# A DLRM tower on one core: ids by spreading or by a repeated read, and interactions in four parts

## What was changed

In the look-up stage the ids of only three tables (0, 1 and 2 of the eleven) are spread through PSUM, now in three banks and ahead of the first look-up. ScalarE widens those three. The turned ids are also stored to a scratch tensor in DRAM and read back by two DMAs that repeat them on all 128 partitions: tables 3 and 4, then 5 to 10. Which engine makes how many one-hot blocks changes: of 96, VectorE makes 71 and not 77. The turning of the dense features and of the first tile's gathered rows moves one table later. The last small table's copy into `xt` is cut in two, first the 128 samples of tile 0.

In the tile stage `interact` has four parts of 32 samples, each followed by a quarter of layer 1 of the tile before. VectorE places the third group of gathered rows before it copies the output of the tile before, and no longer after it. New semaphores (`ids_stored`, `ids_repeated`) are declared in a part of the diff that is left out.

```diff
@@ -28,6 +28,9 @@
     SLOTS = 28
     M = F - 1
     RB = 3
+    SPREAD = 3
+
+    REPEATS = [(3, 5), (5, 11)]
     TR = 125
     TB = 4
...
@@ -36,7 +39,7 @@
     K = len(small)
     tc_of = [tables[f].shape[0] // TR for f in small]
     TCM = max(tc_of)
-    by_vector = [6, 8, 6, 8, 8, 8, 7, 6, 7, 6, 7]
+    by_vector = [6, 7, 6, 7, 7, 8, 6, 6, 6, 6, 6]
     twos = [list(range(i, min(i + 2, K))) for i in range(0, K, 2)]
     assert all(small[two[-1]] - small[two[0]] == len(two) - 1 for two in twos)
...
@@ -87,8 +90,8 @@
         ids_sb = sb("ids_sb", [P, NT, T], I32)
         ids_f = sb("ids_f", [P, NT, K])
         ids_t = sb("ids_t", [K, B], F16)
-        pick = sb("pick", [K, K, TR], F16)
-        ids_wide = sb("ids_wide", [TR, K, B], F16)
+        pick = sb("pick", [K, SPREAD, TR], F16)
+        ids_wide = sb("ids_wide", [P, K, B], F16)
         table = sb("table", [TR, TB, TCM * D])
         table_hi = sb("table_hi", [TR, 2, TCM * D], F32R)
         table_lo = sb("table_lo", [TR, 2, TCM * D], F32R)
...
@@ -109,6 +112,7 @@
         w3 = sb("w3", [P, C2])
         b1 = sb("b1", [P, C1])
         b2 = sb("b2", [P, C2])
+        ids_by_table = nc.dram_tensor("ids_by_table", [K, B], F16, kind="Internal").ap()
         y = distance[0:1, 0, :].rearrange("o (p t) -> o p t", t=NT)
...
@@ -121,7 +125,7 @@
         h_bank = [h_both[:, 0:512], h_both[:, 512:1024]]
         t_bank = ps("t_bank")
         m_bank = ps("m_bank")
-        spread_bank = [m_bank, t_bank]
+        spread_bank = [m_bank, t_bank, x_bank[1]]
         gram = g_bank[:].rearrange("p (h x) -> p h x", h=2)[:, :, 0:16 * M].rearrange("p h (i f) -> p f h i", f=M)
         small_bank = [g_bank, h_both]
...
@@ -175,6 +181,12 @@
         y_ready = sem("y_ready")
         y_stored = sem("y_stored")
+        def wait_for_ids(eng, i):
+            if i < SPREAD:
+                eng.wait_ge(ids_wide_ready, i + 1)
+            else:
+                eng.wait_ge(ids_repeated[0 if i < REPEATS[0][1] else 1], 16)
+
         pair_loads = []
         for (f0, f1), at in zip(bundles, bundle_at):
...
@@ -197,11 +209,22 @@
                     sp.dma_start(table[a:b, i % TB, 0:n], by_row[a:b, :]).then_inc(table_loaded[i % TB], 16)
             sp.dma_start(ids_sb[:], ids.rearrange("(p t) f -> p t f", p=P)).then_inc(ids_loaded, 16)
+            def repeat_ids(k):
+                a, b = REPEATS[k]
+                ids_of = ids_by_table[a:b, :].rearrange("k b -> (k b)").rearrange("(o n) -> o n", o=1)
+                sp.dma_start(ids_wide[:, a:b, :].rearrange("p k b -> p (k b)"),
+                             ids_of.to_broadcast([P, (b - a) * B])).then_inc(ids_repeated[k], 16)
+
             load_table(0)
             load_table(1)
+            sp.wait_ge(ids_t_ready, 1)
+            sp.dma_start(ids_by_table[:], ids_t[:]).then_inc(ids_stored, 16)
+            load_table(2)
+            sp.wait_ge(ids_stored, 16)
+            repeat_ids(0)
             sp.dma_start(dense_sb[:], dense.rearrange("(p t) d -> p t d", p=P)).then_inc(dense_loaded, 16)
-            for i in range(2, TB):
-                load_table(i)
+            load_table(3)
+            repeat_ids(1)
             for i in range(TB, K):
                 sp.wait_ge(hi_ready, i - TB + 1)
...
@@ -254,15 +277,9 @@
                 mm.then_inc(ids_turned, 1)
                 pe.wait_ge(ids_t_ready, 1)
                 pe.wait_ge(pick_ready, 1)
-                for i in range(2):
-                    spread(i)
-
-            def spread(i):
-                if i >= 2:
-
-                    pe.wait_ge(ids_wide_ready, i - 1)
-                pe.matmul(spread_bank[i % 2][0:TR, 0:B], pick[:, i, :], ids_t[:], start=True,
-                          stop=True).then_inc(ids_spread, 1)
+                for i in range(SPREAD):
+                    pe.matmul(spread_bank[i][0:TR, 0:B], pick[:, i, :], ids_t[:], start=True,
+                              stop=True).then_inc(ids_spread, 1)
             def turn_dense():
                 pe.wait_ge(dense_loaded, 16)
...
@@ -298,6 +315,9 @@
                     pe.wait_ge(x_placed[n % 2], n // 2)
                 elif n == 0:
                     pe.wait_ge(dense_placed, 1)
+                elif n == 1:
+
+                    pe.wait_ge(ids_wide_ready, SPREAD)
                 for k, s in enumerate(groups[g]):
                     mm = pe.transpose(x_bank[n % 2][:, k * P:k * P + P], rows[:, t % RB, place_of[s], :], ident[:])
                 mm.then_inc(x_turned, 1)
...
@@ -311,19 +331,18 @@
                 else:
                     pe.wait_ge(z_ready, 2 * t)
-                for half in range(2):
-                    for i in range(16):
+                for part in range(4):
+                    for i in range(8 * part, 8 * part + 8):
                         for j in range(4):
-                            s = t * P + S * j + 16 * half + i
-                            mm = pe.matmul(gram[S * j:S * j + F, :, half, i], xt[:, s, 0:F], xt[:, s, 0:M],
+                            s = t * P + S * j + i
+                            mm = pe.matmul(gram[S * j:S * j + F, :, i // 16, i % 16], xt[:, s, 0:F], xt[:, s, 0:M],
                                            start=True, stop=True)
-                    if half == 1:
+                    if part == 3:
                         mm.then_inc(g_summed, 1)
                     if t > 0:
-                        layer1_pairs(t - 1, half)
-                    elif half == 0:
-                        turn_group(1, 0)
-                        turn_group(1, 1)
+                        layer1_pairs(t - 1, part)
+                    elif part in (0, 2):
+                        turn_group(1, part // 2)
             def turn_pairs(t):
                 pe.wait_ge(z_cleared, 1)
...
@@ -341,14 +360,15 @@
                     pe.matmul(h1_out(c), w1_dense[:, c * P:c * P + P], dense_t[:, t * P:t * P + P], start=(c < 2),
                               stop=False, skip_group_check=True)
-            def layer1_pairs(t, bank):
-                if bank == 0:
+            def layer1_pairs(t, part):
+                if part == 0:
                     pe.wait_ge(zt_copied, t + 1)
-                for c in range(bank, C1, 2):
-                    for k in range(ZC):
-                        mm = pe.matmul(h1_out(c), w1_pairs[:, k, c * P:c * P + P], zt[:, k, :],
-                                       start=False, stop=(k == ZC - 1), skip_group_check=True)
-                mm.then_inc(h1_summed[bank], 1)
+                bank, c = part // 2, part // 2 + part % 2 * 2
+                for k in range(ZC):
+                    mm = pe.matmul(h1_out(c), w1_pairs[:, k, c * P:c * P + P], zt[:, k, :],
+                                   start=False, stop=(k == ZC - 1), skip_group_check=True)
+                if part % 2:
+                    mm.then_inc(h1_summed[bank], 1)
             def layer2(t, half):
                 pe.wait_ge(h1_ready[half], t + 1)
...
@@ -376,12 +396,10 @@
             spread_ids()
             for i in range(K):
                 look_up(i, i % 2)
-                if i + 2 < K:
-                    spread(i + 2)
-                if i == 0:
+                if i == 1:
                     turn_dense()
-                if 1 <= i <= NX:
-                    turn_group(0, i - 1)
+                if 2 <= i <= NX + 1:
+                    turn_group(0, i - 2)
             for t in range(NT):
                 interact(t)
                 if t == 0:
...
@@ -394,11 +412,14 @@
                     turn_next(t, 0, 1)
                 turn_pairs(t)
                 turn_next(t, 2, 3)
+                if t == 0:
+
+                    pe.wait_ge(small_placed, len(twos) + 1)
                 layer1_dense(t)
                 if t > 0:
                     layer3(t - 1)
-            layer1_pairs(NT - 1, 0)
-            layer1_pairs(NT - 1, 1)
+            for part in range(4):
+                layer1_pairs(NT - 1, part)
             layer2(NT - 1, 0)
             layer2(NT - 1, 1)
             layer3(NT - 1)
...
@@ -425,7 +446,7 @@
             for f, n, m in runs(small):
                 op = nc.vector.tensor_copy(ids_f[:, :, n:n + m], ids_sb[:, :, f:f + m])
             op.then_inc(ids_float, 1)
-            for n in range(K):
+            for n in range(SPREAD):
                 op = nc.vector.tensor_copy(pick[:, n, :], ident[0:K, n:n + 1].to_broadcast([K, TR]))
             op.then_inc(pick_ready, 1)
             dve.wait_ge(ids_turned, 1)
...
@@ -436,7 +457,7 @@
                 if i >= 2:
                     dve.wait_ge(small_summed, i - 1)
-                dve.wait_ge(ids_wide_ready, i + 1)
+                wait_for_ids(dve, i)
                 row_of = row_of8 if tc_of[i] == 8 else row_of10
                 n = tc_of[i] * D // 2
                 for half in range(2):
...
@@ -490,11 +511,11 @@
             for i in range(K):
                 split_and_mark(i, i % 2)
-                if i == 1:
+                if i == 2:
```

(29 more changed lines are left out.)

## The computation

```python
# 512 samples; 26 tables of 1000 to 125000 rows x 128, float32; ids are 512 x 26 integers
e = jnp.stack([tbl_f[ids[:, f]] for f in range(26)], axis=1)          # 512 x 26 x 128
combined = jnp.concatenate([dense[:, None, :], e], axis=1)            # 512 x 27 x 128
inter = jnp.einsum('bfd,bgd->bfg', combined, combined)                # 512 x 27 x 27
z = jnp.concatenate([dense, inter[:, iu, ju]], axis=1)                # 351 pairs, f < g
h = jnp.concatenate([z, dense], axis=1)                               # 607 wide
h = jnp.maximum(h @ W_top1 + b_top1, 0.0)                             # 512 wide
h = jnp.maximum(h @ W_top2 + b_top2, 0.0)                             # 256 wide
y = h @ W_top3                                                        # 512 x 1
```

## Where the time went without the edit

| what | before |
|---|---|
| time, median of 3 | 126.93 us |
| the profiled execution's own time | 125.95 us |
| its span | 123.8 us |
| TensorE matmul (PE) busy | 105.0 us, 85% |
| VectorE (DVE) busy | 68.1 us, 55% |
| ScalarE (ACT) busy | 61.9 us, 50% |
| GpSimd (POOL) busy | 68.1 us, 55% |
| mean granted TensorE clock | 0.972 of full |

### One profiled run, no edit

The page is one execution under the profiler, slowest core; times in us unless marked ns, Lnnn a source line. Parts: engine busy times, 40 slices in busy tenths (PEclk is TensorE's granted clock), DMA queues, the critical chain, the costliest instruction groups (busy, mean ns, idle before and its releaser), DMA issues.

```text
span 123.8 us, 3558 instructions
## 1 busy us (share of the span) xinstructions
PE 105.0 (85%) x1515; PEld 82.4 (67%) x1515; DVE 68.1 (55%) x168; ACT 61.9 (50%) x113; POOL 68.1 (55%) x68
## 2 busy tenths in 40 slices
PE   0569999999999999999959569999673997978993
PEld 0236784757777676667738368898563986877890
DVE  5779938799997969979911340153215032052121
ACT  4299369999887699799430250035000323005121
POOL 3877888888888888878888787878300000000000
PEclk9999999999999999999999986999999779999999
DMA  3999985343461649537412121212100000000000
GB/s 66 305 261 275 247 253 130 95 155 103 155 199 33 211 128 313 164 103 214 73 46 68 44 69 48 64 48 64 42 5 5 0 5 0 5 5 0 5 0 1
DMA packets 6360, 12.39 MB, mean 100 GB/s; under 512 B 2762, under 2 KB 3274, under 8 KB 6345
## 3 DMA queue, kind: packets, MB, share of 16 engines
q1 hardware_dynamic: 4425, 8.24, 22.9%
q0 software_dynamic: 1920, 3.94, 11.8%
HBM read 12.16 MB, written 0.00 MB: 98 GB/s over the span
## 4 chain that ended last, share of the span: by engine, by line
PE 68%; DVE 10%; ACT 10%; issue 7%; DMA 3%; SPq 1%; ACTq 0%; DVEq 0%
PE g_bank L318 10%; PE h_both L349 10%; PE g_bank L284 7%; PE h_both L284 7%; PE g_bank L289 7%; PE h_both L289 6%; PE x_bank L302 5%; DVE hot L444 4%; PE m_bank L360 4%; PE t_bank L360 4%; PE h_both L341 4%; DMA table<-in_tbl 3%; ACT table_hi L525 3%; ACT distance L532 2%; DVE table_lo L448 2%
## 5 line engine op out<-in xcount | busy, mean ns | idle before, releaser
L242 POOL DMA_INDIRECT rows<-in_tbl,ids_sb x60 | 67.2, 1121 | 19.2 <-issue 18.0
L444 DVE TENSOR_SCALAR hot<-ids_wide,row_of 125x512 fp32r<-125x512 f16 x77 | 32.8, 485 | 8.3 <-ACT ids_wide L548 8.1
L580 ACT ACTIVATE h<-h_both,b 128x128 f32<-128x128 f32 x8 | 2.5, 364 | 30.5 <-PE h_both L349 30.5
L318 PE MATMUL g_bank<-xt 128*27 128x26 f32 x1024 | 12.7, 195 | 5.3 <-DVE xt L409 2.0
L284 PE MATMUL g_bank<-hot,table_hi 125*128 125x512 f32 x54 | 16.1, 443 | 1.1 <-DVE hot L444 0.9
L318 PEld LDWEIGHTS g_bank<-xt 128*27 128x27 f32 x1024 | 10.9, 108 | 8.0 <-issue 4.6
L448 DVE TENSOR_TENSOR table_lo<-table,table_hi 125x512 fp32r<-125x512 f32 (+1 forms) x22 | 16.1, 732 | 0.0
L349 PE MATMUL h_both<-zt,w_pairs 128*128 128x128 f32 x96 | 12.8, 284 | 1.9 <-issue 1.9
L525 ACT CAST table_hi<-table 125x1024 fp32r<-125x1024 f32 (+1 forms) x11 | 12.4, 1127 | 3.2 <-DMA table<-in_tbl 3.2
L284 PEld LDWEIGHTS g_bank<-hot,table_hi 125*128 125x128 f32 x54 | 10.5, 204 | 5.2 <-issue 2.2
L284 PE MATMUL h_both<-hot,table_hi 125*128 125x512 f32 x42 | 12.9, 430 | 0.7 <-DVE hot L444 0.7
(11 more groups left out here) (49 smaller groups left out, 97.2 us busy)
## 6 DMA issues: line engine op xcount, KB each, us to landing
table<-in_tbl SPq DMA_DIRECT2D x7, 448.0 KB
table<-in_tbl SPq DMA_DIRECT2D x4, 560.0 KB
rows<-in_tbl,ids_sb POOLq DMA_INDIRECT x60, 3.7
w<-in_W_top SPq DMA_DIRECT2D x1, 512.0 KB
table<-in_tbl SPq DMA_DIRECT2D x7, 52.0 KB
table<-in_tbl SPq DMA_DIRECT2D x4, 65.0 KB
dense_sb<-in_r_dense_features SPq DMA_DIRECT2D x1, 256.0 KB, 7.4
w_dense<-in_W_top SPq DMA_DIRECT2D x1, 256.0 KB
```

The costliest lines, as they stand in the source:

```text
L242: pool.indirect_dma_start(rows[:, t % RB, place_of[s], :], None, tables[s - 1], bass.IndirectOffsetOnAxis(ids_sb[:, t, s - 1:s], 0),).then ...
L318: mm = pe.matmul(gram[S * j:S * j + F, :, half, i], xt[:, s, 0:F], xt[:, s, 0:M], start=True, stop=True)
L444: nc.vector.tensor_scalar(hot[:, q, c, :], ids_wide[0:TR, i, :], row_of[:, c:c + 1], None, ALU.is_equal).then_inc(hot_ready_v, 1)
```

## Forecast, written ahead of the run

TensorE was taken to bound both stages, with ScalarE close behind in the look-ups. Gains of 1.2 + 0.8 + 1.9 + 1.0 = 4.9 us led from 126.93 to 122.0 us, between 119.4 and 124.4.

## Timing with the edit

Faster: a run takes 6.1% less time than it did.

| what | before | after |
|---|---|---|
| time, median | 126.92 us (4 runs) | 118.86 us (4 runs) |
| ratio | | 0.9389 (0.9316 to 0.9462) |
| the profiled execution's own time | 125.95 us | 118.66 us |
| its span | 123.8 us | 116.5 us |
| end of the last look-up | 63.72 us | 58.85 us |

The forecast was 122.0 us, 119.4 to 124.4. The kernel became 8.1 us faster by the medians and 7.3 us by the two profiled executions. The last three rows of the table split the 7.3 us: 4.9 in the look-ups, 0.7 between them and the first interaction, 1.7 in the four tiles.

What follows compares the result with a forecast made beforehand.

Steps and rivals of the forecast that it cites:

- The change takes the spreads off TensorE (2.1 us at most): Look-up stage: six spreads of 0.35 us on the chain leave TensorE, worth at most 2.1 us.
- I keep 1.2 us: Look-up stage: of the 2.1 us of spreads, 1.2 us is kept as gain, with ScalarE pacing the middle look-ups.
- ScalarE was forecast as the pace: Middle look-ups: six more one-hot blocks, 8.0 us, against eight widenings less; ScalarE gains some 3.5 us of work.
- the move of six one-hot blocks from VectorE to ScalarE: Look-up stage: six more blocks of 0.72 + 0.62 us on ScalarE, counted as 8.0 us of added work.
- 0.8 us less: Before the first interactions: the last table's 1.09 us copy, cut to a quarter of its samples, takes about 0.3 us.
- 1.9 us: Tile stage: two of three later interactions wait 0.98 us for VectorE's placing behind the output copy; the swap frees it.
- I count 1.0 us of 3.4: Tile stage: four shorter bursts between layer 1 matmuls may hide part of the interactions' stalls, 1.0 us of 3.4.

## Review

### Why the prediction was wrong

**The main cause of the measured 8.1 us is that eight small spreading matmuls left a look-up stage that TensorE bounds.** The look-ups became 4.87 us shorter (their end moved from 63.72 to 58.85 us), the largest part of the 7.3 us between the two traces. With eight such matmuls put back and read by nobody, the last look-up of the changed kernel ended at 62.29 us: 3.4 of the 4.9 us. The time was then 3.2% below the kernel before on the same chip, where the changed kernel is 6.1% below it. With only the changes of the look-ups kept, the look-ups ended at 58.71 us and the kernel was 2.4% faster than before (1.1 to 3.6%). That is about 3.0 us, less than the 5.0 us by which its look-ups end earlier; it is measured against executions of 124.2 us, of which there is no trace that could show where they differ.

**The step that failed: "The change takes the spreads off TensorE (2.1 us at most)", and of it "I keep 1.2 us".** The mechanism, spreads that leave TensorE's chain, was right; the term was much too small. The look-ups gave 4.9 us and not 1.2. Three errors stand in it.

- The spread was priced by its own row, 0.35 us, for the six that stood on the chain. But the high part right behind it is longer too: 2.04 to 2.07 us against 1.81 us in the run with unread spreads. Where nothing else stood between, a spread cost 0.6 us; over all eight the mean was 0.43 us (3.44 by 8), since the turns of gathered rows stood behind some of them. The steady rate without a spread is 1.81 us for 8 matmuls of 512 columns, 226 ns each, at a granted clock of 1.00, the 2.4 GHz level. The Trainium skill, "TensorE: Matmul & The Clock Gate", section "Wait — 56ns, not 53.3ns?", gives 215.7 ns for back-to-back matmuls of 512 columns at that level; the trace is within 5% of it, so little waiting can be left in that row.
- ScalarE was forecast as the pace from mean durations, 0.72 + 0.62 us for a one-hot block. These overlap: in the timeline two distances (the first of a block's two instructions) take 1.34 us and three 1.95 us, two blocks' second instructions 1.14 us and three 1.66 us, so one more costs 0.61 + 0.52 us. Six more are 6.8 us and not 8.0, against eight widenings at about 0.55 us, 4.4 us: 2.4 us more work and not 3.5. ScalarE was busy 34.7 of 36 us from 22 to 58 us, close to its limit, but from 40 us on TensorE never waited for it. It was right that ScalarE can become the pace: with the six blocks moved in the kernel before, where the widenings remain, the chain of waits stood on ScalarE from 17.4 to 36.0 us, and not only to 24.2 us.
- The wait of VectorE for the widenings, 8.1 us in the kernel before, was not priced, because TensorE's matmuls showed only 1.6 us of waiting for blocks. Its weight loads waited too. The last look-up had no spread ahead of it, and its high part still took 2.19 us and not 1.81, with three such waits (PEld is TensorE's weight load):

```profile
60.35 0.19 PEld L284 LDWEIGHTS h_both<-hot,table_hi 125*128 125x128 f32 x1 [0.18 <-DVE hot L444]
60.75 0.19 PEld L284 LDWEIGHTS h_both<-hot,table_hi 125*128 125x128 f32 x1 [0.21 <-DVE hot L444]
61.15 0.30 PEld L284 LDWEIGHTS h_both<-hot,table_hi 125*128 125x128 f32 x2 [0.21 <-DVE hot L444]
```

From 36 to 65 us there are six of them, 1.2 us, in the kernel before and none in the run with unread spreads. Where the 1.4 us lie that the unread spreads did not give back can be read from the traces. Up to the start of the fifth table's high part the kernel before was 1.96 us behind the changed one (32.51 and 30.55 us), and unread spreads gave back only 0.91 us of it (31.46 us): that leaves 1.05 us, where the third table starts 2.9 us earlier on ScalarE. The last five look-ups, from their first high part to the end, took 20.9 us before, 18.2 us in the changed kernel and 19.95 us with unread spreads: that leaves 1.0 us, most of it in high parts with the waits above. In the two ten-block tables between, unread spreads cost 0.6 us more than before. No run isolates these causes. That the widenings, with VectorE's wait for them, are dear when ScalarE is loaded is shown: with unread ones put back, the changed kernel took 127.04 us, 1.5% above the kernel before on the same chip.

**The shares of the one-hot blocks.** The prediction took the move of six one-hot blocks from VectorE to ScalarE as a cost, rightly in sign. Alone in the kernel before, it made the look-ups end 1.0 us later (64.7 against 63.7 us); undone in the changed kernel, they ended 0.5 us earlier (58.3 against 58.8 us). It is no part of the gain.

**The cut of the last table's copy into `xt`: "0.8 us less".** Right: the wait before the first interaction went from 1.38 to 0.68 us, since the copy of 128 samples takes 0.40 us and not the 0.3 us expected.

**VectorE places gathered rows ahead of its copy of the output: "1.9 us".** Right: both waits of 0.98 us are gone. The changed kernel with its interactions in two parts took 117.97 us, and 120.92 us when this swap and the cut copy were undone too: 2.95 us for a forecast of 2.7.

**The interactions in four parts: of the stalls that no semaphore explains, "I count 1.0 us of 3.4".** Not found. The stalls without a semaphore sum to 3.62 us before (0.19 + 0.85 + 1.89 + 0.69) and to 3.58 us after (1.48 + 0.32 + 0.94 + 0.84); they moved. The third tile became 3.7 us shorter (16.83 to 13.14 us between the starts of interactions), because its stalls of 0.85 and 1.89 us, the mean granted clock of 0.72 in the 6 us behind the second, and the wait for the placing are absent, with one stall of 0.94 us in their place. That is not the four parts' work: with two parts put back, that tile had no stall at all and took 12.3 us. The first became 1.7 us longer (10.01 to 11.70 us), with the 1.48 us stall in it and a mean granted clock of 0.78 instead of 0.91. The last, up to the end of the span, became 1.0 us longer. A quarter costs more than half of a half: 64 interaction matmuls and 6 of layer 1 take 0.67 + 0.87 us, where 128 and 12 of the kernel before took 1.27 + 1.53 us (as the trace counts them, two for each float32 matmul of the source), 0.14 us more for each quarter, 1.7 us over three tiles. With two parts put back, the tile stage took 56.5 us against 57.0 us, with 5.1 us of stalls. Four parts brought nothing that these runs can show. Where the stalls fall moved the four tiles' time by more than this forecast term, and no step of the prediction could tell where; that the tile stage came within 1.2 us of its forecast is in part luck.

In sum: 4.9 + 0.7 + 1.7 us of the profiled 7.3 us, where 1.2 + 0.8 + 2.9 had been forecast. The tile stage was overestimated by 1.2 us and the look-ups underestimated by 3.7 us.

### What to carry to other kernels

When the bounding engine's chain has a small instruction between long uniform ones, compare the long ones behind it with those that follow their own kind: the difference belongs to the small one's price, unless their operands came late: the weight loads' waits tell, also where the matmuls show none. Price additional work on an engine by the increase from two to three of a run of equals, not by the mean duration of one, or an engine that still fits will be taken for the pace. When a value passes through an engine only to change its place, look at who waits for that engine's queue: another way for the value frees the consumer from everything that stands ahead in that queue. And before a gain is put down to a new order of the work, look at the same stretch in the trace with the old order put back: a stall or a drop of the clock can be absent there too.

### What the runs showed of the hardware

The stalls of TensorE that no semaphore explains stand in or right behind the bursts of short matmuls in every trace, 3.4 to 6.4 us in sum, and their places are nearly fixed for a program: the kernel before and the same kernel with new shares stall before the same instruction, the second layer 1 matmul of the third tile's second half, for 1.89 and 2.44 us. In the kernel before exactly 128 matmuls (127 of the interactions and 1 of layer 1) stand between its stalls of 0.85 and 1.89 us; the trace has two matmuls for each float32 one of the source. The page of the profile counts the instruction queue with 12 packets and 0.20 MB, about 16 KB each:

```profile
q8 instruction: 12, 0.20, 0.6%
```

The Trainium skill, "Runtime: NRT & Kernel Launch", section "Instruction fetch mechanics", tells of blocks of 16 KiB, 256 instructions, that are fetched while the block before runs, and calls the cost mostly hidden. The size agrees with the instruction queue's row, and 128 matmuls with their weight loads are 256 instructions; that the fetch is mostly hidden isn't borne out if these stalls are the fetch. No run isolates this, so it stays open.

The granted clock fell behind some of these gaps. In the changed kernel TensorE had a stall of 1.48 us and then a wait of 1.94 us at 63.5 to 67.2 us, and from 67.2 to 71.2 us the clock was 0.50, the level of 1.2 GHz:

```profile
64.98:67.21 2.23, 0.30 (x13) 0.73 0.13 39
67.21:71.22 4.01, 4.01 (x19) 0.50 0.20 60
```

(The columns are the stretch in us, its length, TensorE's busy time and instructions, the granted clock, the share of the DMA engines, and GB/s.) The eight matmuls of layer 1's dense part took 1.71 us in it and 0.89 us in the next tile. Behind the stall of 0.94 us in the third tile of the same trace the clock stayed at 1.00.
